# Layer 3 of a graph network: half of a two-tile group's chunks multiplied for one tile alone

**Profiler page.** How to read it: one execution, slowest core, us unless ns; L and a number is a source line. 1 busy time by engine, 2 the same in 40 slices (tenths; PEclk the granted TensorE clock), 3 DMA queues, 4 the chain that set the end, 5 groups by cost and what they waited for, 6 DMA issues and landing times.

```text
span 3351.6 us, 83518 instructions
## 1 busy us (share of the span) xinstructions
PE 3102.3 (93%) x9628; PEld 1668.6 (50%) x9629; DVE 1782.1 (53%) x5065; ACT 1634.0 (49%) x2464; POOL 2341.8 (70%) x2469
## 2 busy tenths in 40 slices
PE   8399999999999969999999999978999999999999
PEld 7244444454444434454455445534555555555554
DVE  8644444444444435555555555544555555555554
ACT  0055454455555534555555555544555555555554
POOL 0277777777777757777777777747777777777772
PEclk9999999999999989999999999999999999999999
DMA  4777777777777767888888888857777777777773
GB/s 164 273 233 238 239 240 240 238 240 240 240 235 242 233 186 236 252 261 252 251 251 251 254 253 252 254 189 221 232 240 239 235 239 238 234 232 233 234 227 114
DMA packets 284596, 783.90 MB, mean 234 GB/s; under 512 B 62378, under 2 KB 62547, under 8 KB 283753
## 3 DMA queue, kind: packets, MB, share of 16 engines
q0 software_dynamic: 196560, 644.25, 64.0%
q10 hardware_dynamic: 55824, 102.78, 8.9%
q1 hardware_dynamic: 31368, 29.86, 2.9%
HBM read 725.30 MB, written 51.38 MB: 232 GB/s over the span
## 4 chain that ended last, share of the span: by engine, by line
PE 43%; POOL 30%; issue 15%; DMA 4%; ACTq 2%; ACT 2%; DVE 2%; SPq 1%; DVEq 1%; POOLq 1%; PEldq 0%
POOL rows L390 29%; PE agg_ps L959 18%; PE prod_ps L902 7%; PE agg_ps L955 5%; PE agg_ps L956 5%; PE prod_ps L906 5%; DMA rows<-table,src_body 3%; PE turn_ps L871 2%; ACT part_hi L544 1%; PE turn_ps L914 1%; PE agg_ps L926 1%; SPq L337 1%; ACTq L237 1%; PE turn_ps L918 1%; DMA table<-rows 1%
## 5 line engine op out<-in xcount | busy, mean ns | idle before, releaser
L390 POOL DMA_INDIRECT rows<-table,src_body x2418 | 2297.6, 950 | 940.3 <-issue 905.3
L541 ACT ACTIVATE hi_ps<-rows 128x512 fp32r<-128x512 f32 x1248 | 707.8, 593 | 1234.9 <-DMA rows<-table,src_body 850.4
L959 PE MATMUL agg_ps<-rows,whole_hot 128*128 128x512 f32 x2340 | 1130.7, 603 | 0.0
L804 DVE TENSOR_TENSOR part_lo<-rows,hi_ps 128x512 fp32r<-128x512 f32 x1248 | 799.7, 680 | 584.6 <-ACT hi_ps L541 583.0
L955 PE MATMUL agg_ps<-part_hi,onehot 128*128 128x512 f32 x1248 | 653.8, 524 | 171.2 <-ACT part_hi L544 147.6
L544 ACT ACTIVATE part_hi<-rows 128x1024 fp32r<-128x1024 f32 x624 | 649.6, 1041 | 0.0
L798 DVE TENSOR_SCALAR onehot<-window,dst_rel 128x128 fp32r<-128x128 bf16 x1248 | 322.4, 312 | 590.3 <-issue 485.9
L959 PEld LDWEIGHTS agg_ps<-rows,whole_hot 128*128 128x128 f32 x2340 | 450.0, 192 | 327.0 <-issue 271.6
L956 PE MATMUL agg_ps<-part_lo,onehot 128*128 128x512 f32 x1248 | 496.2, 398 | 0.0
L955 PEld LDWEIGHTS agg_ps<-part_hi,onehot 128*128 128x128 f32 x1248 | 238.3, 191 | 414.6 <-issue 386.2
L798 DVE TENSOR_SCALAR whole_hot<-window,dst_rel 128x128 f32<-128x128 bf16 x1248 | 315.1, 303 | 0.0
(11 more groups left out here) (116 smaller groups left out, 1882.3 us busy)
## 6 DMA issues: line engine op xcount, KB each, us to landing
tail<-table SPq DMA_DIRECT2D x4992, 2.0 KB
rows<-table,src_body POOLq DMA_INDIRECT x2418
mine<-table ACTq DMA_DIRECT2D x98, 256.0 KB
table<-z ACTq DMA_DIRECT2D x98, 256.0 KB
pair<-x_rows ACTq DMA_DIRECT2D x49, 256.0 KB
pair<-table ACTq DMA_DIRECT2D x49, 256.0 KB
y_rows<-z ACTq DMA_DIRECT2D x49, 256.0 KB
rows<-x_rows SPq DMA_DIRECT2D x3, 2048.0 KB, 19.5
```

The lines of the kernel that those rows point to most:

```text
L390: pool.indirect_dma_start(place, None, table[layer], bass.IndirectOffsetOnAxis(ap=src_body[:, b, s, c:c + 1], axis=0))\
L541: act.activation(hi_ps[:, (s * PAIRED + c) % HI_BANKS, :], rows[:, s, c * D:(c + 1) * D], ACT.Copy).then_inc(hi_ps_made, 1)
L804: dve.tensor_tensor(part_lo[:, s % SPLIT, c * D:(c + 1) * D], rows[:, s, c * D:(c + 1) * D], hi_ps[:, (s * PAIRED + c) % HI_BANKS, :], ALU ...
L959: last = pe.matmul(to, hot, from_rows, start=False, stop=closes and c == CHUNKS - 1)
```

**Starting point.**

- time, median of 3 runs: 3355.92 us (3352.02 to 3356.09)
- the profiled execution: time, span: 3353.36 us, 3351.6 us
- TensorE (PE) busy: 3102.3 us, 93% of the span
- GpSimd (POOL) busy: 2341.8 us, 70%
- VectorE (DVE), ScalarE (ACT) busy: 1782.1 us, 1634.0 us
- indirect gathers (L390): 2418 into `rows`, 950 ns each on GpSimd
- layer 3: first gather, end of the span: 2252.90 us, 3351.6 us

**Computes.**

```python
def gcn(x, W, b):                                  # layers 1 and 2, each followed by relu
    h = x @ W
    norm = dinv[src] * dinv[dst]
    agg = segment_sum(h[src] * norm[:, None], dst, 6250)
    return agg + h * (2.0 * dinv * dinv)[:, None] + b
x = layernorm(x + relu(gcn(relu(gcn(x, W1, b1)), W2, b2)))
x_l = x @ W_l.T + b_l                              # layer 3
agg = segment_sum(x_l[src], dst, 6250)
x = layernorm(x + agg / maximum(deg, 1.0)[:, None] + x @ W_r.T)
```

**Patch.** In layer 3 alone, the branch on "this group meets two tiles" comes before the first chunk. In such a group TensorE reads one more number, `crosses`: 1 if the new tile begins within the first two chunks, 0 if those lie wholly in the old tile. With 1, the old tile gets the first two chunks and the new tile all four; with 0, the old tile gets all four and the new tile the last two. For the number, VectorE works in the setup with the lowest and the highest tile of each half of a group, `ranges` and the DRAM scratch get one more row (two more in the scratch), and a copy of the targets (`dst_rel`) moves from VectorE to ScalarE. Layers 1 and 2 multiply as before.

```diff
-    NUMBERS = 3 * GROUPS + 1
+    NUMBERS = 4 * GROUPS + 1
-    raw_dram = nc.dram_tensor("raw_ranges", (2, GROUPS), i32, kind="Internal").ap()
+    raw_dram = nc.dram_tensor("raw_ranges", (4, GROUPS), fp32, kind="Internal").ap()
...
             act.activation(std[:, 0:1], eps[:, 0:1], ACT.Sqrt)
+            act.wait_ge(edges_loaded, 16)
+            act.activation(dst_rel[:, :], dst_c, ACT.Copy).then_inc(targets_made, 1)
             act.wait_ge(degree_made, 1)
...
-            link(dve.tensor_reduce(group_range[0:GROWS, 0, :], dst_g[0:GROWS], AX.X, ALU.min))
-            link(dve.tensor_reduce(group_range[0:GROWS, 1, :], dst_g[0:GROWS], AX.X, ALU.max))
-            dve.tensor_scalar(range_i[0:GROWS], group_range[0:GROWS], 7, None, ALU.arith_shift_right)\
+            dst_halves = dst_g[0:GROWS].rearrange("p a (h e) -> p (a h) e", h=2)
+            link(dve.tensor_reduce(half_range[:, 0, :], dst_halves, AX.X, ALU.min))
+            link(dve.tensor_reduce(half_range[:, 1, :], dst_halves, AX.X, ALU.max))
+            link(dve.tensor_scalar(half_tile_i, half_range, 7, None, ALU.arith_shift_right))
+            link(dve.tensor_copy(half_tile.rearrange("p m a h -> p m (a h)"), half_tile_i))
+            link(dve.tensor_reduce(group_notes[:, 0, :], half_tile[:, 0], AX.X, ALU.min))
+            link(dve.tensor_reduce(group_notes[:, 1, :], half_tile[:, 1], AX.X, ALU.max))
+            lowest = group_notes[:, 0, :]
+            link(dve.tensor_tensor(group_notes[:, 2, :], half_tile[:, 1, :, 0], lowest, ALU.is_gt))
+            link(dve.tensor_tensor(begins_over[:, :, 0], half_tile[:, 0, :, 1], lowest, ALU.is_gt))
+            dve.tensor_tensor(group_notes[:, 3, :], group_notes[:, 2, :], begins_over[:, :, 0], ALU.subtract)\
                .then_inc(raw_made, 1)
-            dve.tensor_copy(dst_rel[:, :], dst_c)
...
+            link(dve.tensor_reduce(worst2, mixed_f, AX.X, ALU.max))
+            link(dve.tensor_tensor(worst, worst, worst2, ALU.max))
...
+            link(dve.tensor_scalar(masked_f[:, 3 * GROUPS:4 * GROUPS], crosses_f, keep, None, ALU.mult))
...
                             pe.wait_ge(lo_made, pieces_done + ((s + 1) * PAIRED + HI_BANKS))
-                            add_chunks(lo, s, onehot, whole_hot, s % SPLIT, range(CHUNKS - 1))
-                            with pe.If(hi > lo):
-                                last = add_chunks(lo, s, onehot, whole_hot, s % SPLIT, range(CHUNKS - 1, CHUNKS),
-                                                  closes=layer == 2)
-                                if layer == 2:
-                                    last.then_inc(agg_done[layer], 1)
-                                else:
-                                    close(lo)
+                            def add_old(chunks, **marks):
+                                return add_chunks(lo, s, onehot, whole_hot, s % SPLIT, chunks, **marks)
+
+                            def add_new(chunks):
+
                                 pe.wait_ge(agg_taken[layer], lo + 1)
                                 v = pe.snap(pe.snap(met_two) + 1)
                                 pe.reg_mov(met_two, v)
                                 pe.wait_ge(onehot_next_made, v)
-                                last = add_chunks(hi, s, onehot_next, whole_hot_next, s % NEXTS, range(CHUNKS), opens=True)
+                                last = add_chunks(hi, s, onehot_next, whole_hot_next, s % NEXTS, chunks, opens=True)
                                 last.then_inc(split_free, 1)
-                            with pe.Else():
-                                add_chunks(lo, s, onehot, whole_hot, s % SPLIT, range(CHUNKS - 1, CHUNKS)).then_inc(split_free, 1)
+
+                            if layer < 2:
+                                add_old(range(CHUNKS - 1))
+                                with pe.If(hi > lo):
+                                    add_old(range(CHUNKS - 1, CHUNKS))
+                                    close(lo)
+                                    add_new(range(CHUNKS))
+                                with pe.Else():
+                                    add_old(range(CHUNKS - 1, CHUNKS)).then_inc(split_free, 1)
+                            else:
+                                with pe.If(hi > lo):
+                                    add_old(range(CHUNKS // 2 - 1))
+                                    crosses = pe.value_load(ranges[0:1, bass.ds(3 * GROUPS + i * SLOTS + s, 1)], min_val=0,
+                                                            max_val=1)
+                                    with pe.If(crosses > 0):
+                                        add_old(range(CHUNKS // 2 - 1, CHUNKS // 2), closes=True).then_inc(agg_done[layer], 1)
+                                        add_new(range(CHUNKS))
+                                    with pe.Else():
+                                        add_old(range(CHUNKS // 2 - 1, CHUNKS), closes=True).then_inc(agg_done[layer], 1)
+                                        add_new(range(CHUNKS // 2, CHUNKS))
+                                with pe.Else():
+                                    add_old(range(CHUNKS)).then_inc(split_free, 1)
```

More of the change, by code:

```diff
@@ L133, in gnn_program, with small @@
         assert at[0] <= FIRST
-        raw_i = notes[:, 0:2 * GROUPS].bitcast(i32)
-        raw_f = notes[:, 2 * GROUPS:4 * GROUPS]
+        raw_f = notes[:, 0:4 * GROUPS]
         assert NUMBERS <= 2 * D
-        group_range = pair[:, 0, 0:2 * HALVES].bitcast(i32).rearrange("p (m a) -> p m a", m=2)
-        range_i = pair[:, 1, 0:2 * HALVES].bitcast(i32).rearrange("p (m a) -> p m a", m=2)
+        pair_flat = pair[:, :, :].rearrange("p a f -> p (a f)")
+        WIDE = HALVES * 2
+        def small(at, width):
+            return pair_flat[0:GROWS, at * WIDE:at * WIDE + width]
+        half_range = small(0, 2 * WIDE).bitcast(i32).rearrange("p (m a) -> p m a", m=2)
+        half_tile_i = small(2, 2 * WIDE).bitcast(i32).rearrange("p (m a) -> p m a", m=2)
+        half_tile = small(4, 2 * WIDE).rearrange("p (m a h) -> p m a h", m=2, h=2)
+        group_notes = small(6, 4 * HALVES).rearrange("p (m a) -> p m a", m=4)
+        begins_over = small(8, HALVES).rearrange("p (a o) -> p a o", o=1)
         masked_f = notes[:, 4 * GROUPS:4 * GROUPS + NUMBERS]
-        masked_i = pair[:, :, :].rearrange("p a f -> p (a f)")[0:1, 0:NUMBERS].bitcast(i32)
+        masked_i = pair_flat[0:1, 0:NUMBERS].bitcast(i32)
         steps_f = bias[0:1, 0:GROUPS]
@@ L171, in gnn_program @@
         digits_made = sem("digits_made")
+        targets_made = sem("targets_made")
         node_hot_made = sem("node_hot_made")
@@ L299, in _ @@
             sp.wait_ge(raw_made, 1)
-            sp.dma_start(raw_dram.rearrange("m (a p) -> p m a", p=GROWS), range_i[0:GROWS],
+            sp.dma_start(raw_dram.rearrange("m (a p) -> p m a", p=GROWS), group_notes,
                          allow_slow_non_contiguous=True).then_inc(raw_stored, 16)
             sp.wait_ge(raw_stored, 16)
-            sp.dma_start(raw_i, raw_dram.rearrange("m (o g) -> o (m g)", o=1)).then_inc(raw_loaded, 16)
+            sp.dma_start(raw_f, raw_dram.rearrange("m (o g) -> o (m g)", o=1)).then_inc(raw_loaded, 16)
             sp.wait_ge(masked_made, 1)
@@ L643, in _ @@
             dve.wait_ge(raw_loaded, 16)
-            link(dve.tensor_copy(raw_f, raw_i))
             lo_f, hi_f = raw_f[:, 0:GROUPS], raw_f[:, GROUPS:2 * GROUPS]
+            crosses_f, mixed_f = raw_f[:, 2 * GROUPS:3 * GROUPS], raw_f[:, 3 * GROUPS:4 * GROUPS]
             link(dve.tensor_tensor(steps_f, hi_f, lo_f, ALU.subtract))
@@ L663, in _ @@
             link(dve.tensor_tensor(worst, worst, lo_f[:, 0:1], ALU.max))
+            link(dve.tensor_reduce(worst2, mixed_f, AX.X, ALU.max))
+            link(dve.tensor_tensor(worst, worst, worst2, ALU.max))
             link(dve.tensor_scalar(keep, worst, 1.0, None, ALU.is_lt))
-            link(dve.tensor_scalar(masked_f[:, 0:2 * GROUPS], raw_f, keep, None, ALU.mult))
+            link(dve.tensor_scalar(masked_f[:, 0:2 * GROUPS], raw_f[:, 0:2 * GROUPS], keep, None, ALU.mult))
             link(dve.scalar_tensor_tensor(out=masked_f[:, 2 * GROUPS:3 * GROUPS], in0=masked_f[:, GROUPS:2 * GROUPS],
                                           scalar=3.0, in1=masked_f[:, 0:GROUPS], op0=ALU.mult, op1=ALU.subtract))
-            link(dve.tensor_scalar(masked_f[:, 3 * GROUPS:NUMBERS], keep, -float(TILES - 1), float(TILES),
+            link(dve.tensor_scalar(masked_f[:, 3 * GROUPS:4 * GROUPS], crosses_f, keep, None, ALU.mult))
+            link(dve.tensor_scalar(masked_f[:, 4 * GROUPS:NUMBERS], keep, -float(TILES - 1), float(TILES),
                                    ALU.mult, ALU.add))
@@ L681, in _ @@
                .then_inc(bias_pair_made, 1)
+            dve.wait_ge(targets_made, 1)
             dve.wait_ge(lo_loaded, 32)
@@ L954, in add_chunks @@
                         if c < PAIRED:
```

(8 more changed lines are left out.)

**Outcome.** New time over old: 1.0014, so close to no change.

| | before | after |
|---|---|---|
| median | 3353.9 us (20 runs) | 3358.46 us (20 runs) |
| ratio after / before | | 1.0014, 95% interval 1.0007 to 1.002 |
| TensorE busy, matmuls | 3102.3 us, 9628 | 3062.0 us, 9436 |
| layer 3: first gather, last gather | 2252.90, 3293.83 us | 2252.61, 3302.73 us |
| end of the span | 3351.6 us | 3359.9 us |

The change made the kernel 0.14% slower, 4.6 us by the medians (the two profiled executions lie 8.4 us apart). All of it lies in layer 3: the first gather of that layer leaves at the same time in both (2252.61 after, 2252.90 before), so the longer setup cost nothing.

What follows compares the result with a forecast made beforehand. TensorE bounds layer 3, GpSimd close behind: of 64 us saved, the gathers let the layer end near 3309; with 4 us backlog and 1 us setup added, 38 us less. Predicted 3318 us, range 3309 to 3337.

Steps and rivals of the forecast that it cites:

- The step that failed: Layer 3: one read and branch in 48 groups, a branch ahead of every group, unpriced as hidden; setup 1 us.
- The rival that came true: Layer 3: TensorE's sequencer stops running ahead past the extra branch; 208 groups lose 0.4 us each, 3375 us; slower 0.05.
- The saving: Layer 3, 48 two-tile groups: half a pass less each, 1.71 or 0.94 us, 64 us of TensorE at an even split.
- GpSimd is close behind: Layer 3: 819 gathers 1.25 us apart take 1025 us, so the last can leave only about 16 us earlier, at 3278.
- 31 and 4: Layer 3 after the last gather: about 31 us for a backlog-free end, plus 4 us for a rest of backlog.
- 38 us less: Whole kernel: layer ends near 3309, plus 4 us backlog and 1 us setup, hence 38 us less.

**Why the prediction was wrong.**

**The main cause.** The change took 63 us of matmuls from TensorE and gave TensorE's sequencer more to do: one more register read in each of 48 groups, and more branching. The sequencer had no room for it. Its time for a group (two-tile: with edges in two tiles; one-tile: the others), from one group's first read to the next group's (medians of layer 3 from 2300 to 3330 us, without the groups followed by products or by the loop's jump back), beside the time of the group's matmuls:

| | one-tile group | two-tile group |
|---|---|---|
| sequencer, before | 3.4 us | 3.8 us |
| matmuls, before | 2.65 us | 5.3 us |
| sequencer, after | 3.4 us | 4.8 us |
| matmuls, after | 2.65 us | 3.6 or 4.4 us |

Before, a two-tile group let the sequencer gain 1.5 us on the matmuls; now it loses 0.4 to 1.2 us there too. The read is most of it. In a kernel with the branch ahead and 45 us of the matmuls gone, the same read, its value used by nothing, took 0.58% (ratio to before 0.9930 without it, 0.9988 with it): 19 us for 48 reads, and the sequencer's time for a two-tile group went from 3.8 to 4.6 us. With arms and branches like those of the change, chosen by a register that TensorE has already, the kernel was 0.56% faster than before (0.9944); with the read, as changed, it is 0.14% slower (1.0014): a difference of 0.70%, 23 us, though there other groups take the one arm or the other. So the read turns a gain into a loss. In another place it costs no less: put unused into all 208 groups, beside reads that were there already, it cost 150 us, 0.72 us each.

**The step that failed.** The prediction priced what the change adds at 1 us, for the setup, and nothing for the read and the branches, because in the trace of the kernel before reads and branches between groups hide behind queued matmuls. That was seen rightly and read wrongly. Matmuls without gaps show that the sequencer was hidden, not how much room it had. It had little: in a one-tile group it needs 0.6 us or more beyond the 2.65 us of matmuls (in the changed kernel such a group takes 3.2 us or more where the next had to wait for "issue"). Before, it made that up in the second pass of the two-tile groups and behind the products with the weights, some 7.7 us of queued matmuls and transposes per tile. The change shortened the one and lengthened the sequencer's work beside it. This is why only 6 us are lost at the read, and of the waits ahead of a group's first matmul 19 us stand right behind a two-tile group, 38 us one group later, and none right behind the products: the lead runs out on the way.

The Trainium skill (Perfetto Trace Analysis, Sequencer Loop) says that a sequencer pushes engine instructions into a queue and starts executing control instructions itself. The trace agrees: reads and branches have records of their own there, and waits of the matmuls for "issue", with no other engine behind them, came to 24.6 us after the change and to none before (2350 to 3300 us).

**The rival that came true.** The prediction named it: past the extra branch TensorE's sequencer no longer runs ahead, each of 208 groups loses 0.4 us, 83 us in all, and the kernel takes 3375 us. The kind of cause was right: layer 3 lost the 63 us of saving and some 5 us on top, which spread over all groups is 0.33 us each. That this lies near 0.4 is in part luck. The sequencer's time for a one-tile group did not change, the place of the branch costs 7.6 us in all, and what tips the balance is the read in 48 groups. The rival got a chance of 0.05 without a row on the sequencer's room; the trace of the kernel before had such rows, in the records of its two reads per group.

**What was right.** The saving (64 us forecast, 63 counted). That GpSimd is close behind: with 45 us of the matmuls taken away and no new control flow, its gathers left without a wait longer than the 0.30 us between any two, the last at 3282.76 us (3278 forecast; that sum counts 819 distances where 819 gathers have 818, 1.25 us less), and the kernel was 31 us faster. The rest of the layer behind the last gather took 37.7 us there, where the prediction had allowed 31 and 4. So 38 us less was near what a change without new work for the sequencer reaches, and this change was not one.

**What the parts cost.** The branch ahead of the first chunk instead of after the third: 7.6 us. The read after the first chunk of 48 groups, unused: 19 us, where the sequencer's own time grew by about 0.76 us each, 36 us by estimate, so that about half stayed covered. Arms and second branch without the read: the sequencer takes 4.2 us for a two-tile group instead of 3.8, and the 18 us of matmuls that they save on top of the 45 bring no time. All of the new control flow with all matmuls kept: 23 us. Packing the note into a number that is read anyway doesn't help: two register operations in each of 208 groups bring the kernel back to 1.0002, 19 us slower than with the arms chosen without them, 0.09 us a group.

**What stays open.** How much of the lost time is the sequencer's own and how much its echo (late frees, so late splits, so later matmuls) isn't separated. The packed kernel and the one that chooses its arms by an odd or even tile differ in which groups take which arm, too, so the 0.09 us is not clean; the sequencer's time for a one-tile group, 3.48 us in the packed kernel and 3.39 us in the other, agrees with it.

**What to carry to other kernels.**

An engine that multiplies without gaps has two paces, that of its matmuls and that of its instruction stream, and the timeline shows only the slower one. Before you take matmuls away with the help of a note that the engine has to read, find out what its sequencer needs per step: take the time from one step's control instruction to the next step's from the same trace, or add an unused read and see what it costs. Taking work away also takes away the cover under which the control flow ran, so it is worth most where it needs no new decision on the engine that it relieves.

**What the runs showed of the hardware.**

A read of one integer from SBUF into a register of TensorE cost the kernel 0.72 us when it stood in every group, although its value was used by nothing; the sequencer's time for a one-tile group rose by 0.66 us. In 48 groups behind a queue of two matmuls it cost the kernel 0.40 us each. The read itself is 0.30 us in the records, and 0.78 us from its first register operation to the next instruction.

The first group of the loop's body lost the most. Of the 63 us that TensorE stood ahead of first matmuls in the changed kernel, 24 us fell to one group in eight, the one behind the jump back to the start of the loop. In the trace of the kernel before, the sequencer took 4.8 us for a one-tile group followed by the jump and the register operations at the head of the body, and 3.4 us for another. With the read in every group one such place shows a wait of 2.16 us; timeline of PE there, the last group of one body and the first of the next:

```profile
2714.66 1.02 PE L982 MATMUL agg_ps<-tail,whole_hot 128*128 x2
2717.84 0.49 PE L977 MATMUL agg_ps<-part_hi,onehot 128*128 128x512 f32 x1 [2.16 <-issue]
```
